# A two-layer kernel: the first and last round of layer 0 written out, its last tile finished inside layer 1

**Profiler page.** The page is one execution under the profiler, slowest core; times in us unless marked ns, Lnnn a source line. Parts: engine busy times, 40 slices in busy tenths (PEclk is TensorE's granted clock), DMA queues, the critical chain, the costliest instruction groups (busy, mean ns, idle before and its releaser), DMA issues. The chain is left out here.

```text
span 2706.0 us, 60149 instructions
## 1 busy us (share of the span) xinstructions
PE 2466.1 (91%) x21320; PEld 1953.2 (72%) x21320; DVE 1829.6 (68%) x6175; ACT 1322.3 (49%) x2673; POOL 513.2 (19%) x696
## 2 busy tenths in 40 slices
PE   4999999999999999999998378899788988698998
PEld 3888888888878888888887255555456676587776
DVE  5676767676777677676765567877776537454677
ACT  3444544454445444454453256666565653354543
POOL 2000000000000000000000021101156515776451
PEclk9999999999999999999999689999899999899999
DMA  3000000000000000000000100000015673577421
GB/s 97 2 26 26 26 1 26 26 26 20 7 27 27 25 3 26 26 26 1 26 9 5 36 1 9 9 9 9 1 33 149 180 198 94 149 220 214 117 54 29
DMA packets 168143, 135.36 MB, mean 50 GB/s; under 512 B 18784, under 2 KB 157152, under 8 KB 166368
## 3 DMA queue, kind: packets, MB, share of 16 engines
q1 hardware_dynamic: 151600, 105.40, 13.6%
q0 software_dynamic: 12288, 25.19, 3.1%
q10 hardware_dynamic: 4016, 1.38, 0.2%
HBM read 91.80 MB, written 58.98 MB: 56 GB/s over the span
## 5 line engine op out<-in xcount | busy, mean ns | idle before, releaser
L723 PE MATMUL bank<-V,PT 128*128 128x65 f32 x2048 | 255.9, 278 | 0.0
L350 ACT ACTIVATE AOT<-bank 128x512 f32<-128x512 f32 x128 | 77.2, 603 | 359.7 <-PE bank L740 359.7
L1451 DVE TENSOR_REDUCE b_MX<-bank 128x1 f32<-128x512 f32 (+3 forms) x304 | 193.9, 656 | 79.6 <-PE bank L1592 40.8
L723 PEld LDWEIGHTS bank<-V,PT 128*128 128x128 f32 x2048 | 238.2, 191 | 8.8
L332 ACT ACTIVATE tmp<-bank 128x512 f32<-128x512 f32 x264 | 166.9, 655 | 139.9 <-PE bank L681 139.8
L1195 ACT ACTIVATE b_PTb<-bank,b_scal 128x512 f32<-128x512 f32 x288 | 185.8, 689 | 89.1 <-PE bank L1620 47.7
L1110 POOL DMA_INDIRECT b_G<-sorted_out,b_POS x192 | 182.3, 949 | 209.5 <-DMA sorted_out<-b_OB 132.4
L274 POOL TENSOR_TENSOR hlo<-hT,hhi 128x512 fp32r<-128x512 f32 x17 | 27.2, 1599 | 980.7 <-ACTq L323 980.7
L1100 POOL DMA_INDIRECT sorted_in<-b_Y,b_POS x192 | 184.9, 963 | 57.7 <-issue 57.1
L551 DVE TENSOR_TENSOR PT<-bank,mask 128x512 f32<-128x512 f32 x256 | 164.2, 683 | 12.4 <-PE bank L706 12.4
L1226 ACT ACTIVATE b_Pb<-bank,b_nb 128x512 f32<-128x512 f32 x128 | 86.8, 682 | 174.5 <-DVE b_nb L1513 174.5
(11 more groups left out here) (258 smaller groups left out, 6008.5 us busy)
## 6 DMA issues: line engine op xcount, KB each, us to landing
b_WB<-c_leaves SPq DMA_DIRECT2D x288, 97.0 KB
sorted_in<-c_zero SPq DMA_DIRECT2D x96, 192.0 KB, 3.4
b_XB<-sorted_in SPq DMA_DIRECT2D x72, 256.0 KB, 3.3
sorted_out<-b_OB SPq DMA_DIRECT2D x72, 256.0 KB
xl<-L_attn_x SPq DMA_DIRECT2D x17, 256.0 KB, 2.9
x_mid<-xo SPq DMA_DIRECT2D x17, 256.0 KB, 2.0
b_X<-x_mid SPq DMA_DIRECT2D x8, 512.0 KB, 4.2
out<-b_O SPq DMA_DIRECT2D x16, 256.0 KB, 2.7
```

The source lines that it names most:

```text
L723: ins = pe.matmul(ps[h][:, j * W:(j + 1) * W], PT[:, (2 * p + h) % 4, j, :], V[:, s % 2, 8 * half + 2 * j + h, :], start=False, stop=True, ...
L1451: freed(st, dve.tensor_reduce(mine[:, part, h:h + heads], ps, AX.X, ALU.max))
```

**Starting point.**

| what | value |
|---|---|
| time, median of three | 2714.24 us |
| the profiled execution: its time / its span | 2707.75 us / 2706.0 us |
| TensorE (PE) busy | 2466.1 us, 91% |
| VectorE (DVE) busy | 1829.6 us, 68% |
| ScalarE (ACT) busy | 1322.3 us, 49% |
| GpSimd (POOL) busy | 513.2 us, 19% |
| stores of a finished tile (17) | the first issued at 142.5 us, the last of the loop (the fifteenth) at 1380.1 us, the seventeenth at 1526.9 us |

**Computes.**

```python
def L0_attn(x, ...):                                   # x: (8, 1024, 128), float32
    h = layernorm(x) * g + b
    Q, K = phi(h @ Wq), phi(h @ Wk)                    # 16 heads of 64, phi = elu + 1
    V = h @ Wv
    S, z = cumsum(K V^T over t), cumsum(K over t)      # causal linear attention
    x = x + ((Q S) / max(Q z, 1e-6)) @ Wo
    return x + gelu(layernorm2(x) @ Wf1) @ Wf2         # hidden 512
def L0_ffn(x, ...):
    h = layer_norm(x) @ ternary_quant(w1).T + b1       # hidden 512
    return layer_norm(gelu(h)) @ ternary_quant(w2).T + b2
# ternary_quant(w): scale = 1 / mean(|w|); clip(round(w * scale), -1, 1) / scale
# L1_attn: RMS norm, 4 heads on 2 key heads, causal softmax attention, gated residual
# L1_ffn: three routed trees of small MLPs (q, k, v), joined by softmax attention
for block in (L0_attn, L0_ffn, L1_attn, L1_ffn):
    x = layernorm(x + block(x, ...))                   # out: (8, 1024, 128)
```

**Modification.** The loop body now runs for rounds 1 to 14. Round 0 is written out without a tail, and has the quantisation of the MLP weights as steps in it; round 15 is written out without `x1T` and `q`. The tail of the last tile becomes steps of phase B's list. The tile is loaded first, the attention weights are split one at a time, and phase B's weights and first three inputs are loaded by SyncE before the end of phase A. For this, phase A's buffers that the last tail needs lie in one region that phase B's later buffers reuse.

```diff
-    setup = Groups([("wsum", 0), ("wsum", 1), ("wT", 0), ("wT", 1)], [0] * NBANK)
-    first = Groups([("x1T",)] + ahead, setup.after(1), setup.after(1))
-    body = Groups(banks_of(steps), first.after(1), setup.after(1), same=...)
-    final = Groups([st for st in steps if st[0] in TAIL], body.after(ROUNDS), setup.after(1))
+    QUANTISE = {("sc", 0): [("wsum", 0), ("wsum", 1)], ("sc", 5): [("wT", 0)], ("sc", 7): [("wT", 1)]}
+    opens = [x for st in steps if st[0] not in TAIL for x in QUANTISE.get(st, []) + [st]]
+    closes = [st for st in steps if st[0] not in ("q", "x1T")]
+    ends = [st for st in steps if st[0] in TAIL]
+    first = Groups([("x1T",)] + ahead, [0] * NBANK)
+    opening = Groups(banks_of(opens), first.after(1), same=paired)
+    body = Groups(banks_of(steps), opening.after(1), same=paired, origin=1)
+    closing = Groups(banks_of(closes), body.after(ROUNDS - 2), same=paired)
...
 # SyncE, phase A: tile 0 first, then ident, Wq, Wk, Wv, mask, w1, w2
+            sp.wait_ge(xo_stored, 16 * (ROUNDS - 1))
+            early.load(sp)
+            store_tile(sp, ROUNDS - 1, slice(ROUNDS - 1, ROUNDS))
-            for n in range(ROUNDS, ROUNDS + 2):
-                store_tile(n, slice(n - 1, n))
-            sp.wait_ge(xo_stored, 16 * (ROUNDS + 2))
...
+class second_layer_loads:
+    def load(self, sp):
+        for n in range(self.NX):
+            self.load_x(sp, n)
+        for dst, src in self.loads:
+            sp.dma_start(dst, src).then_inc(self.w_loaded, 16)
...
 # ScalarE, phase A
+            split_weights(0)
+            act_steps(act, [("x1T",)], first, 0, None)
+            split_weights(1)
+            act_steps(act, ahead[:4], first, 0, None)
+            split_weights(2)
+            act_steps(act, ahead[4:], first, 0, None)
+            act_steps(act, opens, opening, 0, 0)
+            with act.Fori(1, ROUNDS - 1) as i:
+                act_steps(act, steps, body, i, i)
+            act_steps(act, closes, closing, 0, ROUNDS - 1)
...
 # TensorE, phase A
-            run([("x1T",)] + ahead, first, 0, None, None, 0)
-            for i in range(ROUNDS):
-                run(steps, body, i, i // NC, i, i + 1)
-            run([st for st in steps if st[0] in TAIL], final, 0, None, ROUNDS, None)
+            pe_steps(pe, [("x1T",)] + ahead, first, 0, None, None, 0)
+            pe_steps(pe, opens, opening, 0, 0, None, 1)
+            for i in range(1, ROUNDS - 1):
+                pe_steps(pe, steps, body, i, i // NC, i - 1, i + 1)
+            pe_steps(pe, closes, closing, 0, NG - 1, ROUNDS - 2, None)
...
 # phase B: ticks of its list; its first score tiles ("st") are at tick 0, its first norm at -26
+    when = {"wo": -24, "x2T": -16, "f1": -16, "f2": -13, "x3T": -8, "w1": -7, "hT": -1, "w2": 1}
+    for st in tail.steps:
+        at(when[st[0]], ("z",) + st)
...
 # VectorE, phase B
+            one, _, weaving = tail.dve(dve, first_tail)
             for st in steps:
                 kind = st[0]
-                if kind == "nf":
+                if kind == "z":
+                    one(st[1:])
+                    if st[1] in ("wo", "f2", "w1", "w2"):
+                        queue.append((("z", st[1]), weaving[0]))
+                elif kind == "nf":
```

More of the change, by code:

```diff
@@ L23, with __init__, take, filled @@
 CLEARS = 16
+REGION = 20000
+class Carver:
+    def __init__(self, region):
+        self.region, self.used = region, 0
+    def take(self, shape):
+        size = 1
+        for n in shape[1:]:
+            size *= n
+        ap = self.region[:, self.used:self.used + size]
+        self.used += size
+        assert self.used <= REGION
+        if len(shape) == 2:
+            return ap
+        letters = "abcd"[:len(shape) - 1]
+        return ap.rearrange(f"p ({' '.join(letters)}) -> p {' '.join(letters)}", **dict(zip(letters[1:], shape[2:])))
+class Part:
+    def __init__(self, groups, tag):
+        self.groups, self.tag = groups, tag
+        self.slot = {name[1:]: place for name, place in groups.slot.items() if name[0] == tag}
+    def filled(self, name, i):
+        return self.groups.filled((self.tag,) + name, i)
+    def free(self, name, i):
+        return self.groups.free((self.tag,) + name, i)
+    def drained(self, name, i):
+        return self.groups.drained((self.tag,) + name, i)
 class Groups:
-    def __init__(self, names, before, undrained=(0,) * NBANK, held=(), held_banks=(), same={}):
+    def __init__(self, names, before, undrained=(0,) * NBANK, held=(), held_banks=(), same={}, origin=0):
         self.undrained = undrained
@@ L45, in __init__ @@
         self.before, self.per = list(before), count
+        self.start = [b - origin * p for b, p in zip(before, count)]
     def after(self, rounds):
@@ L153, in phase_a @@
         sem = lambda name: ctx.enter_context(nc.semaphore(name))
+        cv = lambda shape: carver.take(shape)
+        KT = cv([P, NM, N])
+        wo, wf1, wf2 = cv([P, NM, D]), cv([P, HF]), cv([P, NF, D])
+        w1T, w2T = cv([P, HF]), cv([P, NF, D])
+        lng, hln, b1r, b2r = cv([P, 6]), cv([P, 2, NF]), cv([P, HF]), cv([P, D])
+        xr, AOT = cv([P, NS, D]), cv([P, NM, N])
+        x1, x01, xn2, xa, xo = [cv([P, NS, D]) for _ in range(5)]
+        hT2, GT, hb = cv([P, N]), cv([P, NF, N]), cv([P, NS, HF])
+        bst, mv, rs, pad = cv([P, 2, NS, 6]), cv([P, 2, NS, 2]), cv([P, 2, 4, NS]), cv([P, 1])
         mask = sb("mask", [P, P])
@@ L287, in _, with split_weights @@
         @block.scalar
         def _(act):
[L289 to L293, removed]
+            def split_weights(n):
+                act.wait_ge(wqkv_loaded[n], 16)
+                act.activation(whi[:, n, :], wqkv_raw[:, n, :], ACT.Copy).then_inc(whi_ready, 1)
@@ L361, in _ @@
-            act.wait_ge(w2_loaded, 16 * W2_DMAS)
-            act.wait_ge(xn_ready, 1)
-            act.activation(xs[:, :, :], xl[:, :, :], ACT.Copy).then_inc(x_used, 1)
-            run([("x1T",)] + ahead, first, 0, None)
-            with act.Fori(0, ROUNDS) as i:
-                run(steps, body, i, i)
-            run([st for st in steps if st[0] in TAIL], final, 0, None)
-        @block.vector
-        def _(dve):
-            count, base = [0], [0]
+            act_steps(act, opens, opening, 0, 0)
@@ L514, in next_tile, with one @@
                 def next_tile():
-                    dve.wait_ge(x_loaded, i * 16 + 32)
+                    dve.wait_ge(x_loaded, tile * 16 + 32)
                     yield from layernorm(xl, xn, xn_ready, 0)
                 tokens = lambda ap: ap[:, :].rearrange("p (s d) -> p s d", d=D)
-                for st in steps:
+                def one(st):
                     kind = st[0]
@@ L546, in run @@
                         p = st[1]
-                        if p == 0:
+                        if p == 0 and grp is not closing:
                             weaving[1] = next_tile()
@@ L592, in run, with end, _ @@
                         weaving[0] = after_w2()
-                finish()
-                if late is not None:
-                    dve.wait_ge(xo_ready, late + 1)
-                if grp is body:
-                    written(("st", NS - 1, 1))
+                def end():
+                    finish()
+                    if late is not None:
+                        dve.wait_ge(xo_ready, late + 1)
+                    if grp in attending:
+                        written(("st", NS - 1, 1))
+                return one, end, weaving
+            def run(steps, grp, i, tile, late):
+                one, end, _ = begin(grp, i, tile, late)
+                for st in steps:
+                    one(st)
+                end()
+            return begin, run, layernorm
+        @block.vector
+        def _(dve):
+            begin, run, layernorm = dve_tools(dve)
+            dve.wait_ge(x_loaded, 16)
+            for _ in layernorm(xl, xn, xn_ready, 0):
+                pass
             RSTD = 1 + RSQRT_STEPS
@@ L603, in _, with forget @@
             DVE_ROUND = 5 * LN + (RSTD + 3 + NS) + 1 + 6 * NS + NM // 2
-            run(ahead, first, 0, -1, None)
-            setup_steps = count[0]
-            with dve.Fori(0, NG) as g:
+            def forget(g):
                 dve.memset(S[:, :, :, :], 0.0).then_inc(state_ready, 1)
@@ L610, in _ @@
                 dve.memset(pad[:, :], 0.0)
-                with dve.Fori(0, NC) as c:
-                    i = g * NC + c
-                    base[0], count[0] = i * DVE_ROUND + setup_steps, 0
-                    run(steps, body, i, i, i)
-                    assert count[0] == DVE_ROUND, count[0]
-            base[0], count[0] = ROUNDS * DVE_ROUND + setup_steps, 0
-            run([st for st in steps if st[0] in TAIL], final, 0, None, ROUNDS)
+            run(ahead, first, 0, -1, None)
+            forget(0)
@@ new lines, in _ @@
+            dve.wait_ge(w_loaded, 48)
+            run(opens, opening, 0, 0, None)
+            dve.wait_ge(w2_loaded, 16 * W2_DMAS)
+            opening_steps = count[0]
```

(200 more changed lines are left out.)

481 lines of the change are left out of this document (170 added, 311 removed).

**Outcome.** Faster: a run takes 2.4% less time than it did.

The changed kernel takes 2648.17 us (median of four runs, 2645.92 to 2656.38) against 2716.01 us for the kernel before beside it: a ratio of 0.9758, 95% interval 0.9733 to 0.9783, so 66 to 68 us less. The profiled execution took 2645.92 us, its span 2644.1 us.

The account below looks back on a forecast made before the run. TensorE was taken to bound layer 0, with only the start and the seam waiting on chains. Terms of 20 + 21 + 10 + 40 = 91 us off 2714 gave 2623; 5 us taken back for stalls made 2628 us, range 2604 to 2656.

Parts of the forecast that it names:

- The start: Start of layer 0: tile and first weights loaded first, no quantisation there; first q block at 20 us, not 42; 20 us less.
- The empty tail: Round 0 of layer 0: its tail's matmuls and transposes go, about 24 us, counted as 21 because the quantisation moves in.
- The q blocks of the seventeenth tile: Round 15 of layer 0: 8 blocks of three matmuls at about 0.41 us go, 9.8 us, counted as 10.
- The seam: Between layer 0's dense stretch and layer 1's first score tiles: both chains side by side, 75 us for 115, 40 less.
- 5 us for all stalls: Between the two chains: 5 us taken back from the gain for stalls of in-order VectorE and ScalarE.
- merely shift: Everything outside the four terms, the loop included: it should only move in time, no size given.

**Why the prediction was right in direction and too large in size.**

The kernel got 66 to 68 us shorter because TensorE no longer waits, or works for nothing, at the two ends of layer 0. The forecast was 2628 us, 86 us less; its range of 2604 to 2656 holds the measured 2648. Two causes carry the gain. The seam between the layers is 27.5 us shorter: from TensorE's last work for round 15 to layer 1's first residual it took 157.3 us before and 129.8 after. With the whole seam undone (the last tail alone, its store awaited, the loads behind it) the kernel lost about 28 us of its gain, in a seam that was 7 us longer still than the one before. And round 0 no longer runs a tail on zeroed buffers: putting its matmuls back as stand-ins on constants, with nothing depending on them, cost 22 us by the clock and 22.1 us in the trace. The earlier start adds 12 us and round 15 without its q blocks 6; these two are read from the traces, and no run puts them back.

The forecast's four terms against what was measured:

- The start, taken as 20 us. The first q block did come 23.8 us earlier (15.6 against 39.4 us), but with the tail's matmuls put back the second round's tile came only 12 us earlier than before (195.9 against 207.8). The step that failed is the price of the quantisation, which moved from the start into round 0: the forecast took 3 us for it there, counting the tail's 24 us as 21. Without the quantisation the same tile came 8.5 us earlier than in the changed kernel (165.3 against 173.8), and 5.6 to 7.5 earlier than in four other traces with the same round 0. TensorE stands idle 2.1 us before the first sum for the quantisation, and in the stretch behind it, from 40 to 60 us, its granted clock was 0.73 and 0.76, against 1.00 without the quantisation. The other 3 to 4 us weren't isolated.
- The empty tail, taken as 24 us of busy time from the rows of one round: stand-ins for its matmuls cost 22, and are busy somewhat longer than the tail itself. The step held, since TensorE stays the bound of the round that is written out. With the start, the forecast was 20 + 21 = 41 us, and the second round's tile came 34.0 earlier.
- The q blocks of the seventeenth tile, taken as 24 matmuls of 0.41 us, 10 us: 6 us, the lead growing from 31.7 at the last tile's low part (a step of POOL, once per round) to 37.7 at the end of round 15. The size is what failed: 0.41 us is how long one matmul takes, and the next one starts before it is through. They start 0.23 us apart (rows below the list), so 24 of them take about 5.5 us.
- The seam, taken as 40 us, with both chains side by side in 75 us in place of 115. At layer 1's first score tiles, its first attention products, it gave 33 (124 us became 91 from the end of round 15 on); 6 were lost again by the first residual, as the tail's last product and norm now run beside layer 1's first tiles. The step that failed is that the two chains were taken to run side by side with 5 us for all stalls, where each engine follows a single list. VectorE stood idle 9.3 us for the tail's projection with layer 1's first norm, long supplied with its input, behind it; finishing that norm first brought the score tiles 7.2 us nearer to the projection, and the kernel to 2635.4 us, 12 us less by the clock. The Trainium skill, "PSUM — Partial Sum Buffer", section "Engine vs sequencer instructions", says the same of the queues of VectorE, ScalarE and GpSimd: they are strictly first in, first out. The trace agrees, with those 9.3 us. TensorE itself waited 11.7 us at the start of layer 1 for the preparations on VectorE, which the forecast had not priced either; no run takes that wait away.

Matmuls of the q blocks, in round 15 of the kernel before (start, us, engine, instruction):

```profile
1457.52 0.40 PE L680 MATMUL bank<-hlo,whi 128*128 128x512 f32 x1
1457.75 0.39 PE L681 MATMUL bank<-hhi,wlo 128*128 128x512 f32 x1
1457.99 0.39 PE L679 MATMUL bank<-hhi,whi 128*128 128x512 f32 x1
1458.22 0.39 PE L680 MATMUL bank<-hlo,whi 128*128 128x512 f32 x1
```

With the tail by itself again, and the loads still ahead, the kernel lost about 16 us of its gain, and its seam was 21 us longer; with the loads alone put back, about 6 us by the clock (intervals that overlap) and 7 in the trace. So the weaving is the larger part of the seam's gain, and the loads the smaller.

The sum of the sizes measured, 12 + 22 + 6 + 27.5, less 2 in the loop and 3 behind the first residual, is about 62 us, the difference of the two spans (61.9). The difference of the medians, 67.8 us, is some 6 us more: the profiled execution of the kernel before, at 2707.75 us, was 8 us under that kernel's median, and that of the changed kernel 2 us under its own. Layer 0 itself varies so much: in five traces with the same layer 0 the low part of tile 15 came between 1319.0 and 1325.7 us, as TensorE waited for VectorE in more or fewer rounds of the loop. The kernel without the quantisation had no such wait. It was 16 us faster by the clock, and in its trace tile 15 came 16.4 us earlier, 8.5 by tile 2 and 8 in the loop; the forecast had let the loop merely shift. Why those waits go with the quantisation stays open.

**What to carry to other kernels.**

Work that runs on empty buffers in the first round of a loop, on the engine that bounds the loop, is worth most of its busy time once the round is written out: matmuls that stood in for it, busy 30 us, cost 22 here. That busy time is the group's own, or the spacing of its starts, and not count times mean: matmuls of 0.39 us started 0.23 us apart. What is moved from a prologue into a round must be priced there, on the engine that will wait for it: the lead at the first instruction is not the lead at the next round. When two chains are merged into one list, look on each engine for the first instruction that waits for the slower chain and put what is ready ahead of it; here one such swap on VectorE gave 7 us.

**What was not expected of the hardware.**

The same program was granted different clocks in the same stretch from run to run. From 40 to 60 us the changed kernel and the one whose last tail runs by itself before layer 1 have the same instructions, as they differ only behind round 15. The first had clocks of 0.73 and 0.76, the second (span, busy PE, PEld, DVE, ACT, POOL; clock, DMA share, GB/s):

```profile
40.00:50.00 10.00, 8.35 (x88) 7.26 (x85) 8.54 (x21) 1.79 (x3) 0.00 (x0) 0.85 0.01 2
50.00:60.00 10.00, 9.30 (x112) 8.00 (x112) 9.59 (x42) 2.39 (x4) 0.00 (x0) 1.00 0.01 2
```

The granted clock has two levels, 1.2 and 2.4 GHz, and a mean between them is a share of each. In both TensorE had stood idle 2.1 us before the sums of the quantisation; from 50 to 60 us it was partly at the lower level in the first run and not in the second, and the next tile's low part came at 89.2 us in the first and at 87.0 in the second. At 0.76 the busy column reads 10.00 and at 1.00 it reads 9.30, with more instructions done. The Trainium skill, "Perfetto Trace Analysis", in its opening note, calls matmul busy time a bad metric for how close a kernel is to roofline, because matmuls are pipelined. These rows agree that it misleads, with 107 instructions in the stretch that is busy 10.00 and 112 in that of 9.30; here the clock makes the difference.
